# A feature-interaction tower: one-bank ring entries, the Gram of a block in one go, one period per block

## What was changed

- The ring has three entries of one bank (256 columns by two operands) instead of two of two banks; every product, high part and low part is made in two halves (`HC` = 256), and the first two operands are chosen in a pass of their own into two of the banks.
- `mid` has three banks instead of two, and the Gram of a block is made in one go over the three and copied in two instructions; the order of the samples inside a block is changed for that (`row_of`).
- One period per block replaces two slots, with a new order on each engine; the parts of the next block's operands (`keep_op0`, `square`, `keep_op1`, `square_low`) are done in the period before.
- `LOOK` is (4, 9, 14): 14 fields are looked up in the first tile, 9 in the second, 4 in every later one; the others are gathered.
- The preparation of the dense weights moves from ahead of the loop into the first two periods; the last pair's second layer and first dense layer use `acc` alone.

```diff
-LOOK = 7
+LOOK = (4, 9, 14)
+HC = COLS // 2
+PICKS = 2 * PRODUCTS
+BANKS = {(1, 0): 0, (1, 1): 1, (2, 0): 2, (2, 1): 0, (3, 0): 2, (3, 1): 1}
...
-        ring = [ps(f"ring{n}", [P, 2, COLS]) for n in range(2)]
+        ring = [ps(f"ring{n}", [P, 2, HC]) for n in range(3)]
-        mid = ps("mid", [P, 2, COLS])
+        mid = ps("mid", [P, 3, COLS])
+        op0, op1 = ring[1], ring[0]
...
+            def period(it, p):                                   # ScalarE
+                top, t = ahead(it, p, 1)
+                if top:
                     split_top(it, t % 2, t)
+                middle, t = ahead(it, p, 2)
+                if middle:
+                    split_mid(it, t % 2, t)
+                turned, t = ahead(it, p, 3)
+                if turned:
                     keep_embT(it, t % 2, t)
+                if there:
+                    high(1, 0)
+                    high(1, 1)
+                done, kx = stage(it, p, 1)
                 if done:
                     copy(x1[:, kx % 2, :], px[:, :]).then_inc(x1_ready, 1)
+                if there:
+                    high(2, 0)
+                    high(2, 1)
+                full, j = stage(it, p, 3)
+                if full:
+                    keep_gram(j)
+                if more:
+                    keep_op0(it, k + 1)
+                    square(it, k + 1)
+                if there:
+                    high(3, 0)
...
+                if done:
                     copy(erow[...], mid[:, 1, ...]).then_inc(erow_ready, 1)
                     copy(xT[...], mid[:, 0, ...]).then_inc(xT_ready, 1)
+                if more:
+                    keep_op1(it, k + 1)
+                if there:
+                    high(3, 1)
...
+            def period(it, p):                                   # VectorE
+                if there:
+                    multiply(1, 0)
+                    multiply(1, 1)
+                turned, t = ahead(it, p, 3)
+                if turned:
+                    keep_embT(it, t % 2, t)
                 if there:
+                    low(1, 0)
+                    low(1, 1)
+                    multiply(2, 0)
+                    multiply(2, 1)
+                    low(2, 0)
+                    low(2, 1)
+                look, t = ahead(it, p, 0)
+                if look:
+                    compare(it, t, 0)
...
+                    multiply(3, 0)
+                if more:
+                    square_low(it, k + 1)
+                if there:
+                    low(3, 0)
...
+                if there:
+                    multiply(3, 1)
+                    low(3, 1)
...
+                def choose(e, c):                                # TensorE
+                    if (e, c) == (1, 0):
+                        wait(pe, opA_ready, count(it, 2 * PB, 2 * k + 2))
+                    elif (e, c) == (3, 1):
+                        if more:
+                            wait(pe, sq_lo, count(it, PB, k + 2))
+                    else:
+                        before = {(1, 1): 0, (2, 0): -1, (2, 1): 1, (3, 0): 3}[e, c]
+                        wait(pe, lo_ready, count(it, PICKS * PB, PICKS * k + before))
...
+                if there:
+                    choose(1, 0)
+                    choose(1, 1)
+                if done:
+                    convolve(kx, 3)
+                if there:
+                    choose(2, 0)
+                    choose(2, 1)
+                full, j = stage(it, p, 3)
+                if full:
...
+                    correlate(j)
+                if there:
+                    convolve_squares()
+                    convolve(k, 1)
+                if more:
+                    choose_first(it, k + 1)
+                if there:
+                    choose(3, 0)
+                look, t = ahead(it, p, 1)
+                if look:
+                    wait(pe, gram_kept, count(it, PB, p - 2))
+                    look_up(it, t, 0)
+                tower(0)
+                if there:
+                    convolve(k, 2)
+                if done:
                     wait(pe, x1_ready, count(it, PB, kx + 1))
...
+                if more:
+                    choose_second(it, k + 1)
+                if there:
+                    choose(3, 1)
+                tower(1)
...
+                turn, t = ahead(it, p, 2)
+                if turn:
+                    wait(pe, xT_ready, count(it, PB, p))
+                    turn_embedding(it, t % 2, t)
+
+            periods(pe, period)
```

More of the change, by code:

```diff
@@ L111, in stage @@
[L111 to L128, removed]
+        for p in range(PB if it < ITERS else TAIL):
+            emit(it, p)
@@ L131, in build, with stage, of_pair, ahead @@
+def stage(it, p, lag):
+    return not isinstance(it, int) or 0 <= it * PB + p - lag < NB, p - lag
+def of_pair(it, p, at):
+    return p == at % PB and (not isinstance(it, int) or 0 <= it - at // PB < ITERS), -(at // PB)
+def ahead(it, p, at):
+    t = p // BLOCKS + 1
+    return p % BLOCKS == at and (not isinstance(it, int) or it * PAIR + t < TILES), t
 def build(nc, dram, tables, out):
     ROWS2 = PAIR * TB
-    S = sum(t.shape[0] == SMALL for t in tables)
-    G = F - LOOK
-    assert all(t.shape[0] == SMALL for t in tables[:S]) and LOOK <= S <= 2 * LOOK
@@ L137, in in_groups, with first_field @@
-    def in_groups(t):
-        return [range(0, LOOK), range(LOOK, S)] if isinstance(t, int) and t < PAIR else [range(0, LOOK)]
+    S = LOOK[-1]
+    G = F - LOOK[0]
+    assert all((t.shape[0] == SMALL) == (f < S) for f, t in enumerate(tables))
+    SPANS = [range(a, b) for a, b in zip((0,) + LOOK, LOOK)]
+    WIDE = max(map(len, SPANS))
+    def in_groups(it, t):
+        tile = it * PAIR + t if isinstance(it, int) else PAIR
+        return SPANS[:max(1, len(SPANS) - tile)]
+    def first_field(it, t):
+        return in_groups(it, t)[-1][-1] + 1
@@ L141, in build, with lookups, landed @@
+    def lookups(it, t):
+        if isinstance(it, int) and it * PAIR + t < PAIR:
+            return len(SPANS) * (it * PAIR + t)
+        return count(it, PAIR, t - PAIR) + 2 * len(SPANS) - 1
+    def landed(it, n, tile):
+        return count(it, 16 * G, 16 * G * (tile // 2 + 1)) - 16 * (first_field(0, n) - LOOK[0])
     with ExitStack() as ctx:
@@ L405, in _ @@
             copy(w0h[:, :, :], w0ab).then_inc(w0_high, 1)
[L406 to L412, removed]
+            for g in range(len(SPANS)):
+                keep_looked(0, 0, g)
             split_top(0, 0, 0)
@@ new lines, in _, with period, multiply, low @@
+            square_low(0, 0)
+            def period(it, p):
+                there, k = stage(it, p, 0)
+                more, _ = stage(it, p, -1)
+                def multiply(e, c):
+                    wait(dve, picked, count(it, PICKS * PB, PICKS * k + 2 * (e - 1) + c + 1))
+                    if e == 1:
+                        wait(dve, opA_ready, count(it, 2 * PB, 2 * k + 2))
+                    bank = ring[BANKS[e, c]]
+                    dve.tensor_tensor(bank[:, :, :], bank[:, 1:2, :].broadcast_to([P, 2, HC]), opA[:, k % 2, :, c * HC:(c + 1) * HC],
+                                      ALU.mult).then_inc(product, 1)
+                def low(e, c):
+                    n = PICKS * k + 2 * (e - 1) + c
+                    wait(dve, hi_ready, count(it, PICKS * PB, n + 1))
+                    wait(dve, layer0, count(it, ENTRIES * PB, ENTRIES * (k - 1) + e + 1))
+                    at = slice(c * HC, (c + 1) * HC)
+                    dve.tensor_tensor(lo[:, e - 1, :, at], ring[BANKS[e, c]][:, :, :], hi[:, e - 1, :, at].bitcast(F32),
+                                      ALU.subtract).then_inc(lo_ready, 1)
+                if there:
[3 more added lines that the diff above has]
+                if turned:
@@ L626, in slot @@
+                rest_, t = ahead(it, p, 1)
+                if rest_:
                     split_rest(it, t % 2, t)
[L627 to L630 removed]
+                least, t = ahead(it, p, 2)
+                if least:
                     split_low(it, t % 2, t)
                 if there:
[L633 to L635 removed]
@@ new lines, in period @@
+                if more:
+                    square_low(it, k + 1)
+                if there:
+                    low(3, 0)
+                for half in range(2):
+                    mlp, s = of_pair(it, p, L1_AT[half])
+                    if mlp:
+                        wait(dve, h1_hi, count(it, 2, 2 * s + half + 1))
+                        m = slice(2 * half, 2 * half + 2)
+                        dve.tensor_tensor(h1l[:, m, :], acc[:, :].rearrange("p (m b) -> p m b", b=ROWS2),
+                                          h1h[:, m, :].bitcast(F32), ALU.subtract).then_inc(h1_lo, 1)
@@ L656, in slot @@
                                           ALU.subtract).then_inc(z1_lo, 1)
-                for half in range(2):
-                    there, s = stage(it, q, L1_LAG + half, S_IT)
-                    if q == (L1_LAG + half) % S_IT and there:
```

(138 more changed lines are left out.)

506 lines of the change are left out of this document (194 added, 312 removed).

## The program it belongs to

```python
e = jnp.stack([tbl_f[ids[:, f]] for f in range(39)], axis=1)      # 2048 x 39 x 16
x, outs = e, []
for W in (W0, W1):                                                # 128 x 39*39, 128 x 128*39
    inter = (x[:, :, None, :] * e[:, None, :, :]).reshape(B, -1, 16)
    x = jnp.einsum('bid,hi->bhd', inter, W)
    outs.append(x.sum(axis=-1))
h = jnp.concatenate([jnp.concatenate(outs, -1), dense_ctx], axis=1)   # 2048 x 272
h = relu(h @ W_top1 + b_top1); h = relu(h @ W_top2 + b_top2)      # 512, 256
y = h @ W_top3
```

## Where the time went without the edit

| | us |
|---|---|
| median of 3 runs (890.15 to 891.4) | 890.54 |
| the profiled execution, its time | 888.96 |
| the profiled execution, its span | 887.1 |
| PE busy (share of the span) | 772.7 (87%) |
| DVE busy | 635.5 (72%) |
| ACT busy | 586.4 (66%) |
| POOL busy | 485.8 (55%) |
| mean granted TensorE clock | 0.987 |

### Its profile

The page is one execution under the profiler, slowest core; times in us unless marked ns, Lnnn a source line. Parts: engine busy times, 40 slices in busy tenths (PEclk is TensorE's granted clock), DMA queues, the critical chain, the costliest instruction groups (busy, mean ns, idle before and its releaser), DMA issues.

```text
span 887.1 us, 16988 instructions
## 1 busy us (share of the span) xinstructions
PE 772.7 (87%) x6032; PEld 608.0 (69%) x6032; DVE 635.5 (72%) x701; ACT 586.4 (66%) x901; POOL 485.8 (55%) x502
## 2 busy tenths in 40 slices
PE   0247777899999999999999999999999999999997
PEld 0225555677777777777777777777777777778777
DVE  2767677688776877778777778778777778777720
ACT  1445667576767768676777768676767768676842
POOL 6877776574737567475737566475737576000000
PEclk9999898999999999999999999999999999999999
DMA  8501111110101111110101111110101111000000
GB/s 174 169 8 21 16 23 13 22 16 12 24 12 24 12 21 14 18 17 11 22 12 24 12 22 12 22 14 11 22 12 24 13 22 12 9 9 9 8 9 2
DMA packets 63713, 20.59 MB, mean 23 GB/s; under 512 B 51917, under 2 KB 62507, under 8 KB 63474
## 3 DMA queue, kind: packets, MB, share of 16 engines
q1 hardware_dynamic: 47746, 16.07, 8.0%
q0 software_dynamic: 15936, 4.11, 5.8%
HBM read 14.87 MB, written 0.01 MB: 17 GB/s over the span
## 4 chain that ended last, share of the span: by engine, by line
PE 52%; DVE 21%; ACT 12%; issue 10%; POOL 3%; DMA 1%; SPq 0%; ACTq 0%; DVEq 0%; POOLq 0%
PE acc L753 9%; DVE ring L603 8%; PE ring L709 7%; PE px L724 6%; PE mid L737 6%; PE px L725 6%; PE px L728 6%; DVE lo L614 6%; ACT hi L366 5%; DVE onehot L542 5%; POOL emb L352 3%; PE acc L868 3%; ACT parts L366 2%; PE mid L823 2%; PE mid L682 2%
## 5 line engine op out<-in xcount | busy, mean ns | idle before, releaser
L352 POOL DMA_INDIRECT emb<-in_tbl,idx x498 | 485.6, 975 | 265.1 <-issue 196.5
L603 DVE TENSOR_TENSOR ring<-ring,opA 128x1024 f32<-128x1024 f32 x192 | 229.8, 1226 | 100.1 <-PE ring L709 93.7
L366 ACT ACTIVATE hi<-ring 128x1024 fp32r<-128x1024 f32 x192 | 196.7, 1025 | 136.2 <-DVE ring L603 103.4
L614 DVE TENSOR_TENSOR lo<-ring,hi 128x1024 fp32r<-128x1024 f32 x192 | 229.3, 1221 | 24.9 <-ACT hi L366 21.5
L724 PE MATMUL px<-hi,w0h 128*128 128x512 f32 x384 | 176.0, 458 | 0.0
L709 PE MATMUL ring<-embT,c 117*128 117x512 bf16 x320 | 116.4, 398 | 47.0 <-DVE lo L614 38.7
L753 PE MATMUL acc<-gram,w1T 128*128 128x128 f32 x1170 | 155.2, 284 | 0.0
L725 PE MATMUL px<-hi,w0l 128*128 128x512 f32 x384 | 153.9, 401 | 0.0
L753 PEld LDWEIGHTS acc<-gram,w1T 128*128 128x128 f32 x1170 | 138.7, 193 | 8.1 <-issue 8.1
L366 ACT ACTIVATE gram<-mid 128x640 f32<-128x640 f32 x128 | 90.4, 706 | 63.7 <-PE mid L737 62.6
L728 PE MATMUL px<-lo,w0h 128*128 128x512 f32 x384 | 121.0, 397 | 0.0
(11 more groups left out here) (100 smaller groups left out, 808.1 us busy)
## 6 DMA issues: line engine op xcount, KB each, us to landing
diag<-erow SPq DMA_DIRECT2D x512, 10.0 KB
emb<-in_tbl,idx POOLq DMA_INDIRECT x498
idb<-in_idsT SPq DMA_DIRECT2D x14, 218.8 KB
w1T<-in_W1T SPq DMA_DIRECT2D x1, 2496.0 KB, 12.0
idb<-in_idsT SPq DMA_DIRECT2D x2, 437.5 KB
gram<-in_tabs SPq DMA_DIRECT2D x1, 875.0 KB
gram<-in_denseT SPq DMA_DIRECT2D x1, 640.0 KB, 21.6
gram<-in_W_top SPq DMA_DIRECT2D x1, 512.0 KB, 12.5
```

Of the source, the lines that this page charges most:

```text
L352: pool.indirect_dma_start(out=emb[:, n, f - LOOK, :], out_offset=None, in_=tables[f], in_offset=bass.IndirectOffsetOnAxis(ap=idx[:, n, f:f ...
L366: return act.activation(dst, src, ACT.Copy)
L603: dve.tensor_tensor(ring[e % 2][:, :, :], ring[e % 2][:, 1:2, :].broadcast_to([P, 2, COLS]), opA[:, k % 2, :, :], ALU.mult).then_inc(produ ...
L614: op = dve.tensor_tensor(lo[:, e - 1, :, :], ring[e % 2][:, :, :], hi[:, e - 1, :, :].bitcast(F32), ALU.subtract)
```

## Measured

Run time went up by 6.5%.

| | before | after |
|---|---|---|
| median, us | 890.35 (4 runs) | 946.97 (944.3 to 950.25, 4 runs) |
| ratio | 1 | 1.0645, 95% interval 1.0607 to 1.0682 |
| profiled span, us | 887.1 | 942.2 |
| PE busy, us | 772.7 | 772.1 |
| DVE busy, us | 635.5 | 665.6 |

The change made the kernel 6.5% slower, 56.6 us. TensorE is busy as long as before, although lookups that the forecast put at 11 us are gone, and the span has 55 us more in which it isn't. The list of TensorE's waits from 100 to 800 us after the change (us in total, times, longest) shows where; it answers to the earlier trace rows, where the same wait was 30.9 us.

A forecast was written before the change was run, and what follows sets the result against it. Away from its ends TensorE's in-order queue was taken to bound the kernel; 890.5 us plus 6 for the loop plus 12 for the start gave 908 us, range 862 to 945; faster 0.36, the same 0.06, slower 0.58.

The forecast's parts named there:

- The halves: Products and low parts as two 512-element instructions: VectorE pays 0.9 us more per block, 58 us in all, and has room.
- 31 us of old waits go: In the loop, TensorE's selection matmuls no longer wait for VectorE's low parts, 30.9 us in all before the change.
- The sum for the loop: Over all blocks: 48 us of new wait against 31 us of old waits and 11 us of lookups, plus 6 us.
- The edge of the period as the cause: ScalarE's copies delay VectorE's low part before TensorE chooses the next block's second entry: 0.75 us per block, 48 us.
- The start: Second tile gathers 30 fields, not 25; ScalarE asks near 62 us, gathers end near 73 us: some 12 us of standstill.
- The lookups: From the second tile on, 47 field lookups fewer: 11 us of TensorE and 24 us of VectorE removed.

The follow-up runs named there:

- the best of three orders: Changed kernel with the second operand's selection and copy early, next block's first entry ahead of tower work, last entry behind entry 2's accumulation: 944.96 us, ratio 1.0613.

## Review

### Why the prediction was right in its direction and wrong in its size

The forecast was 908 us in a range of 862 to 945, slower with 0.58; measured were 947 us. The change costs 56.6 us, and no single place in the kernel holds it. Two steps of the sum failed: the halves' cost was put at nothing because VectorE had room, and the old waits were taken as gone, with all new wait looked for at the period's edge. The largest part of the cost is the cutting of products, high parts and low parts into halves, 20.5 us by itself. Undone or made one at a time, the parts measured:

| part | us | by |
|---|---|---|
| products, high and low parts in halves | 20.5 | the halves alone in the old kernel, 909.9 us |
| place of one selection (entry 2's second half) | 15.6 | moved behind the Gram, 931.4 us |
| standstill at the start | 10.4 | the second tile's split made later, 936.5 us |
| longer tail | 6.5 | the two traces, not tried |

These add up to 53.0 us; the second and third were also taken away together (922.6 us) and add up. That the halves cost the same in the new order as in the old was not tried. Nor is the sum the whole account: the change also saves lookups, 11 us by the forecast's rate, so by this estimate some 15 us of its cost (56.6 - 53.0 + 11) have no name yet. The traces put the halves and the selection at one place: TensorE runs its queue in order, and every entry has to go through multiply, round and subtract on two other engines before its bank can be filled again; 68.8 of the 84 us that TensorE waits between 100 and 800 us end with that subtraction.

- **The halves: seen, mis-sized, and put at nothing in the sum.** The prediction counted 12 x 76 ns a block, 58 us of VectorE, and said that VectorE had room. That is 152 ns for each of the six further instructions of a block. With the halves alone, in the old order, they cost 62 ns each, 23.8 us of VectorE's time and 12.1 us of ScalarE's, and the kernel took 20.5 us longer, 909.9 us. An engine that is idle 28% of the span had no room there: between 100 and 800 us before the change VectorE was idle 164 us, and 80.6 of them ended with a selection of TensorE, a wait for its turn. Nor was the added time simply handed on. Of the 3.1 us that a pair of tiles took longer, 1.4 are waits of TensorE and 1.7 are its own matmuls: in the block with the longest wait, which grew from 1.90 to 2.27 us, its granted clock fell from 1.00 to 0.90 and the same matmuls were busy 13.9 us in place of 12.3. The prediction had no such term. The Trainium skill, in "VectorE: DVE Perf Modes", section "The TRN2 errata", gives a float32 tensor_tensor add of N elements as (N+151)/0.96 ns, 691 ns for 512 and, by an estimate from that formula, 1224 ns for 1024. This trace agrees for one product: 692 ns and 1226 ns. In a row two halves take 1.29 us, so the second costs less than that.
- **"31 us of old waits go": this step failed.** The sum for the loop, plus 6 us or 0.09 us a block, set 48 us of new wait at the period's edge against 31 us of old waits and 11 us of lookups. Waits for a low part did not go, they rose from 30.9 to 68.8 us between 100 and 800 us. From block 12 to the last the loop lost 0.70 us a block, 36 us.
- **The edge of the period as the cause: wrong.** The forecast had the copies behind the transposes delay the next block's second entry. The trace shows that wait (9.3 us for the copy between 100 and 800 us), but with the copy and the last entry earlier the kernel took 977.1 us, and with the best of three orders 945.0: the wait moved to the squares or to the next selection. The selection that did cost time on its own is that of the second half of entry 2, and the prediction didn't look at it. It asks for a bank 2.4 us after TensorE began to fill it, with 1.5 us of accumulation and little else in between; multiply, round and subtract have emptied it only after 3.0 us, and 1.3 us of Gram work stand just behind. Behind that Gram work the kernel took 15.6 us less. TensorE's idle time stayed as it was, in other places; what fell is its busy time, 772.1 to 754.2 us, since more of its matmuls follow right behind another and fewer run at the lower clock.
- **The start: right.** Forecast were 12 us, because the second tile gathers 30 fields and ScalarE asks for them near 62 us. ScalarE waited 10.48 us, until 76.10 us, and with the split of these rows made later 10.4 us came back.
- **The lookups: about right in the loop, hidden in the total.** With the old number of lookups the changed kernel took 950.8 us against 947.0, ratios whose intervals overlap. In the traces it lost 0.98 us a block from block 12 on, not 0.70, 14 us more (11 were forecast), and was 6.1 us ahead at block 12, because the second tile gathered five fields fewer.
- **The tail was not in the sum.** The last pair's dense layers in one bank ended 6.5 us later: by the traces about half are two longer waits for the bank, 2.4 us each and not 0.7, and half are the same matmuls at a granted clock of 0.87, not 1.00.

### What to carry to other kernels

An engine's idle share says nothing of room where engines hand one buffer round in order: halving the instructions of VectorE, busy 72% of the time, and of ScalarE, busy 66%, made the kernel 20.5 us longer. A longer wait of the matrix engine can cost more than itself: there 0.4 us more of waiting in a block came with 1.5 us more of matmuls, at a lower granted clock. Before a buffer is cut into smaller ones, go down the order of the waiting engine and compare, for each refill, the work between fill and refill with the length of the chain that empties it (here 1.5 us against 3.0). And an engine that runs in order must not ask for a transfer before the transfer's own engine can have made it: the place of one split cost 10 us.

### What the runs showed that was not expected

TensorE's granted clock, 1.00 in every steady stretch of 50 us before the change from 300 us on, falls for some microseconds at a time after it: five of the ten stretches from 300 to 800 us show 0.93 or 0.97. With the halves alone four do, with the one selection moved behind the Gram one. By stretch of 4 us, after the change (busy time of PE, PEld, DVE, ACT and POOL, then clock, DMA share and GB/s):

```profile
416.00:420.00 4.00, 4.00 (x44) 3.72 (x42) 2.31 (x5) 2.88 (x6) 3.09 (x4) 1.00 0.14 16
420.00:424.00 4.00, 2.40 (x17) 1.75 (x17) 4.00 (x6) 2.08 (x5) 3.09 (x4) 0.88 0.21 42
424.00:428.00 4.00, 4.00 (x20) 2.90 (x18) 1.59 (x4) 2.26 (x5) 3.08 (x4) 0.69 0.11 15
428.00:432.00 4.00, 4.00 (x34) 3.57 (x34) 2.50 (x4) 2.71 (x7) 2.97 (x4) 1.00 0.06 6
```

TensorE had been idle 1.6 of 4 us when the clock went from its upper level (2.4 GHz) towards the lower (1.2 GHz). In the chain the 16 Gram matmuls there took 2.17 us, against 1.29 at the upper level:

```profile
395.81 1.29 PE mid L785 x16
...
422.66 2.17 PE mid L785 x16
```

So a wait at the selections is paid twice in places. In a pair of tiles granted 1.00 the changed kernel took 104.1 us (491.31 to 595.44), in the next, granted 0.98, 104.9; 99.4 us were taken before. The clock is thus the smaller part of the loop's loss there.
